# Twelve full expert tiles moved between the steps of the last images in a convolution, attention and mixture-of-experts kernel

### What does this kernel compute?

```python
x = x + conv(group_norm(x))                       # L0
t = to_tokens(x)                                  # (16, 256, 128)
t = t + attention(layer_norm(t))                  # 8 heads of 16, causal, softmax, W_o
# mixture of experts on xf = layer_norm(t), N = 4096 tokens, D = 128, F = 512, E = 8
probs = softmax(xf @ Wr / 2.5)
topk_vals, topk_idx = top_k(probs, 2)             # two experts per token
topk_vals = topk_vals / sum(topk_vals)
w = zeros((N, E)).at[arange(N)[:, None], topk_idx].add(topk_vals)
for e in range(E):
    h = gelu(xf @ W1[e] + b1[e])
    out = out + w[:, e:e+1] * (h @ W2[e] + b2[e])
x = from_tokens(t + out)
```

### What does the change do?

The first twelve tiles hold only full tiles that the rows of images 0 to 9 fill whatever the routing (5,120 rows in 8 lists leave at least 12 full tiles). Their table is made in slot 66, and they wait only for the stores of those images. The tiles are cut in halves: from slot 71 on, each engine issues one half of a tile's work behind its work of the slot, so nine halves, from half 0 on, stand in slots 73 to 81, and the rest after the slots. The second table (tiles 12 to 38) follows behind the last slot. The running counts are summed by TensorE in PSUM along with the positions, in place of GpSimd's additions. Images 10 and 11 are routed at the shorter lag, images 12 and 13 in groups of their own. GpSimd's result buffers grow from 4 to 12, and its stores in the drain are issued in another rhythm. The transposed rows and the result of W2 have one PSUM bank each in place of two. The diff, cut to its core; `x_copy`, `aim`, `y_bias` and `y_scale` on VectorE and the Gelu on ScalarE keep their work and follow the same halves, and the second table takes the tiles already taken off each expert's number:

```diff
-GROUPS = ((0, 2), (2, 4), (4, 6), (6, 8), (8, 10), (10, 12), (12, 14), (14, 15), (15, 16))
-LATE = 12
-YBUF = 4
+GROUPS = ((0, 2), (2, 4), (4, 6), (6, 8), (8, 10), (10, 12), (12, 13), (13, 14), (14, 15), (15, 16))
+LATE, OTHER_BANK = 10, 12
+EARLY_GROUPS = 5
+EARLY = (2 * (GROUPS[EARLY_GROUPS - 1][1] * HW) - E * (SLOT - 1)) // SLOT
+TILE_SLOT = 73
+YBUF = 12
...
-        def x_banks(i):
-            return bank[i % 2][:, 0:SLOT]
+        x_bank, y_bank = bank[0][:, 0:SLOT], bank[1][:, 0:2 * C]
+        hidden_banks = ((bank[2], bank[3]), (o_bank, ln1_bank))
 
         def h_banks(i, f):
-            return bank[4 + 2 * (i % 2) + f // 2][:, (f % 2) * SLOT:(f % 2 + 1) * SLOT]
-
-        def y_banks(i):
-            return bank[2 + i % 2][:, 0:2 * C]
+            return hidden_banks[i % 2][f // 2][:, (f % 2) * SLOT:(f % 2 + 1) * SLOT]
+
+        def route_bank(m):
+            return qk_bank if m >= OTHER_BANK else ln1_bank
...
             eng.wait_ge(tables, 1)
-            eng.wait_ge(rows_stored, 16 * 2 * TILES)
+            eng.wait_ge(rows_stored, 16 * 4 * GROUPS[EARLY_GROUPS - 1][1])
             load_rows(0)
             load_weights(0)
             load_rows(1)
             for i in range(MT):
+                if i + 2 == EARLY:
+                    eng.wait_ge(tables, 2)
+                    eng.wait_ge(rest_stored, 16 * 2 * (TILES - 2 * GROUPS[EARLY_GROUPS - 1][1]))
                 if i + 2 < MT:
                     load_rows(i + 2)
                 if i + 1 < MT:
...
                         eng.indirect_dma_start(out=d_rows, out_offset=bass.IndirectOffsetOnAxis(slot[:, c, i:i + 1], 0),
-                                               in_=rows[:, c, i, :], in_offset=None).then_inc(rows_stored, 16)
+                                               in_=rows[:, c, i, :], in_offset=None).then_inc(
+                            rows_stored if i < 2 * GROUPS[EARLY_GROUPS - 1][1] else rest_stored, 16)
                 stored[0] = end
...
+            def blocks_in(t):
+
+                if t < 4 * B:
+                    return (0, 1, 0, 1)[t % 4]
+                return ((0, 2, 1, 1) if t < TILE_SLOT - 1 else (0, 2, 1, 0))[t % 4]
...
-                if group_at(t, 24, 20) is not None:
-                    count_seen(group_at(t, 24, 20))
-                if slots_ready(t) and t % 4 in ((1, 3) if t < 4 * B else (1, 2, 3)):
-                    store_rows(slots_ready(t) - 1, 1)
+                if slots_ready(t) and blocks_in(t):
+                    store_rows(slots_ready(t) - 1, blocks_in(t))
+                if t == TILE_SLOT + 5:
+                    send_rows(0)
+                    sent = 1
...
+                if t >= TILE_SLOT - 1:
+                    tile_half(t - TILE_SLOT)
+
+            def tile_half(half):
+
+                if half % 2 == 0 and half // 2 + 1 < MT:
+                    gelu(half // 2 + 1)
+                elif half == -1:
+                    gelu(0)
...
-                base_bc = base[:, :].rearrange("p (o e) -> p o e", o=1).broadcast_to(over(t, E))
-                eng.tensor_tensor(posf[:, t, :], ln1_bank[:, 0:n * E].rearrange("p (t e) -> p t e", e=E),
-                                  base_bc, ALU.add).then_inc(pos_read, 1)
+                counted = route_bank(GROUPS[g][0])
+                run_bc = run[:, g:g + 1, :].broadcast_to(over(t, E))
+                eng.tensor_tensor(posf[:, t, :], counted[:, 0:n * E].rearrange("p (t e) -> p t e", e=E), run_bc, ALU.add)
+                eng.tensor_tensor(run[:, g + 1, :], counted[:, n * E:(n + 1) * E], run[:, g, :], ALU.add).then_inc(pos_read, 1)
...
+            def first_table():
+
+                eng.wait_ge(pos_read, EARLY_GROUPS)
+                link(eng.tensor_tensor(count[:, :], run[:, EARLY_GROUPS, :], base[:, :], ALU.subtract))
+                tiles_of(count[:, :], full_steps, full)
+                prefix(full, ends)
+                expert_of(early, ends)
+                link(eng.tensor_tensor(part_n[:, early, :], past[:, early, :], over_tiles(full[:, 0:E - 1], early), ALU.mult))
+                link(eng.tensor_reduce(t_first[:, early, 0], part_n[:, early, :], X, ALU.add))
+                link(eng.tensor_tensor(t_local[:, early, 0], tile_no[:, 0:EARLY], t_first[:, early, 0], ALU.subtract))
+                link(eng.tensor_scalar(t_row[:, early, 0], t_local[:, early, 0], float(SLOT), None, ALU.mult))
+                eng.tensor_copy(where[:, 0, early], t_expert[:, early, 0])
+                eng.scalar_tensor_tensor(where[:, 1, early], t_expert[:, early, 0], float(N), t_row[:, early, 0], ALU.mult,
+                                         ALU.add).then_inc(tables, 1)
...
+            def second_counts():
+
+                eng.wait_ge(pos_read, len(GROUPS))
+                link(eng.tensor_tensor(count[:, :], run[:, len(GROUPS), :], base[:, :], ALU.subtract))
+                eng.tensor_tensor(dcount[:, 0:E - 1], count[:, 1:E], count[:, 0:E - 1], ALU.subtract)
+                tiles_of(count[:, :], above_steps, ntiles)
+                link(eng.tensor_tensor(ntiles[:, :], ntiles[:, :], taken[:, :], ALU.subtract))
+                prefix(ntiles, ends)
...
+                if t == 4 * B + 2:
+                    first_table()
+                if t == 4 * B + 5:
+                    tiles_taken()
+                if t >= TILE_SLOT - 2:
+                    tile_half(t - TILE_SLOT)
...
+            second_counts()
+            tile_half(LAST_SLOT + 1 - TILE_SLOT)
+            second_table()
+            for half in range(LAST_SLOT + 2 - TILE_SLOT, 2 * MT):
+                tile_half(half)
...
-                eng.wait_ge(seen_done, t.stop)
+                n = t.stop - t.start
+                eng.wait_ge(r_keep, g + 1)
                 wait(eng, lg_read, issued["logits"])
                 wait(eng, res_copied, min(t.stop // 2 + 9, B))
                 wait(eng, pos_read, g)
                 issued["positions"] += 1
-                out = ln1_bank[:, 0:(t.stop - t.start) * E]
-                mm(out, below[:, :], keep[:, t, :].rearrange("p t e -> p (t e)"), start=True, stop=False)
-                mm(out, all_ones[:, :], seen[:, t, :].rearrange("p t e -> p (t e)"), start=False, stop=True).then_inc(r_pos, 1)
+                out = route_bank(GROUPS[g][0])
+                mm(out[:, 0:n * E], below[:, :], keep[:, t, :].rearrange("p t e -> p (t e)"), start=True, stop=False)
+                mm(out[:, n * E:(n + 1) * E], all_ones[:, :], keep[:, t.stop - 1, :], start=False, stop=False)
+                for k in range(n - 1):
+                    last = mm(out[:, (k + 1) * E:(n + 1) * E].rearrange("p (t e) -> p t e", e=E), all_ones[:, :],
+                              keep[:, t.start + k:t.start + k + 1, :].broadcast_to([128, n - k, E]), start=False,
+                              stop=(k == n - 2))
+                last.then_inc(r_pos, 1)
...
+            def x_transpose(i):
+                eng.wait_ge(x_in[i % XBUF], 16 * (i // XBUF + 1))
+                wait(eng, max_done, 4 * B)
+                if i:
+                    eng.wait_ge(x_copied, i)
+                for h in range(2):
+                    last = eng.transpose(x_bank[:, h * 128:(h + 1) * 128], xrow[:, i % XBUF, h, 0:C], ident[:, :])
+                last.then_inc(xt_done, 1)
+
+            def up(i):
+                eng.wait_ge(x_copied, i + 1)
+                eng.wait_ge(w_in[i % WBUF], 16 * (i // WBUF + 1))
+                if i == 0:
+                    eng.wait_ge(exp_done, 4 * B)
+                if i == 1:
+                    eng.wait_ge(o_taken, B)
+                    eng.wait_ge(lg_read, OTHER_BANK)
+                    eng.wait_ge(pos_read, groups_before(OTHER_BANK - 1))
+                if i >= 2:
+                    eng.wait_ge(gelu_done, i - 1)
+                for f in range(FC):
+                    last = mm(h_banks(i, f), wpack[:, i % WBUF, f * 128:(f + 1) * 128], xT[:, i % 2, :], start=True, stop=True)
+                last.then_inc(up_done, 1)
+
+            def down(i):
+                eng.wait_ge(gelu_done, i + 1)
+                if i:
+                    eng.wait_ge(y_biased, i)
+                for h in range(2):
+                    for f in range(FC):
+                        last = mm(y_bank[:, h * C:(h + 1) * C], g_sb[:, i % 2, f, h * 128:(h + 1) * 128],
+                                  wpack[:, i % WBUF, F + f * C:F + (f + 1) * C], start=(f == 0), stop=(f == FC - 1))
+                last.then_inc(down_done, 1)
+
+            def tile_half(half):
+
+                i = half // 2
+                if half < 0:
+                    x_transpose(half + 2)
+                    if half == -1:
+                        up(0)
+                elif half % 2 == 0:
+                    if i + 2 < MT:
+                        x_transpose(i + 2)
+                    if i + 1 < MT:
+                        up(i + 1)
+                else:
+                    down(i)
...
```

(179 more changed lines are left out.)

102 lines of the change are left out of this document (46 added, 56 removed).

### Where does the old version spend its time?

The page is one execution under the profiler, slowest core; times in us unless marked ns, Lnnn a source line. Parts: engine busy times, 40 slices in busy tenths (PEclk is TensorE's granted clock), DMA queues, the critical chain, the costliest instruction groups (busy, mean ns, idle before and its releaser), DMA issues.

```text
span 544.3 us, 9202 instructions
## 1 busy us (share of the span) xinstructions
PE 409.1 (75%) x2906; PEld 326.1 (60%) x2906; DVE 262.2 (48%) x929; ACT 212.7 (39%) x479; POOL 208.7 (38%) x356
## 2 busy tenths in 40 slices
PE   0718356988988899898989731129999999999724
PEld 0307245666666666666766521018999999999712
DVE  5876443345446565656653345402434434434334
ACT  1074214455555555554535311004343443443302
POOL 5701110002222254455535546712454454554500
PEclk9968766899999999999979855558999999999955
DMA  8997445355433454554500001146677777776288
GB/s 308 421 419 289 116 122 165 76 156 126 109 108 85 120 133 138 138 139 136 138 23 32 31 16 34 49 138 205 227 241 215 241 232 222 242 230 213 74 212 261
DMA packets 62529, 89.52 MB, mean 164 GB/s; under 512 B 5968, under 2 KB 53008, under 8 KB 60432
## 3 DMA queue, kind: packets, MB, share of 16 engines
q1 hardware_dynamic: 57712, 79.15, 48.4%
q0 software_dynamic: 4544, 9.38, 5.2%
q10 hardware_dynamic: 224, 0.40, 0.2%
HBM read 47.68 MB, written 41.22 MB: 163 GB/s over the span
## 4 chain that ended last, share of the span: by engine, by line
PE 56%; DVE 16%; DMA 8%; issue 7%; SPq 4%; POOL 4%; ACT 3%; POOLq 0%; ACTq 0%
PE banks L1256 13%; PE banks L1247 12%; PE banks L1121 5%; PE banks L1101 4%; PE banks L1084 3%; PE banks L1096 3%; DMA max_rows<-max_row 3%; POOL expert_rows L479 3%; SPq L365 2%; DVE scratch L694 2%; PE banks L1107 2%; DMA qk_parts_list<-qk_parts 2%; DVE neg_blk L776 2%; PE banks L1238 2%; PE banks L1138 1%
## 5 line engine op out<-in xcount | busy, mean ns | idle before, releaser
L776 DVE TENSOR_REDUCE neg_blk<-banks 128x6 f32<-128x768 f32 x64 | 61.2, 956 | 98.0 <-PE banks L1101 97.9
L505 POOL DMA_INDIRECT expert_out<-scratch,target x78 | 74.6, 957 | 87.0 <-DVE target L973 74.0
L609 ACT ACTIVATE scratch<-banks,wpack 128x256 f32<-128x256 f32 x156 | 61.0, 475 | 80.4 <-PE banks L1247 80.4
L574 ACT ACTIVATE probs<-banks 128x768 f32<-128x768 f32 x64 | 51.8, 810 | 78.7 <-PE banks L1107 78.1
L1256 PEld LDWEIGHTS banks<-wpack,scratch 128*128 128x128 f32 x624 | 75.6, 192 | 3.0 <-ACT scratch L609 1.0
L1256 PE MATMUL banks<-wpack,scratch 128*128 128x128 f32 x624 | 76.1, 275 | 0.6 <-ACT scratch L609 0.6
L1247 PE MATMUL banks<-scratch,wpack 128*128 128x256 f32 x312 | 75.8, 387 | 0.0
L479 POOL DMA_INDIRECT expert_rows<-rows,slot x64 | 63.0, 984 | 23.7 <-issue 16.8
L1247 PEld LDWEIGHTS banks<-scratch,wpack 128*128 128x128 f32 x312 | 57.7, 195 | 6.5
L962 DVE TENSOR_TENSOR scratch<-banks,wpack 128x256 f32<-128x256 f32 x39 | 16.5, 424 | 86.0 <-PE banks L1256 86.0
L1121 PE MATMUL banks<-probs,v_sb 128*32 128x256 f32 (+1 forms) x512 | 55.3, 338 | 2.9 <-ACT o_sb L579 2.9
(11 more groups left out here) (201 smaller groups left out, 665.9 us busy)
## 6 DMA issues: line engine op xcount, KB each, us to landing
wpack<-in_wpack SPq DMA_DIRECT2D x39, 578.0 KB, 3.8
expert_rows<-wpack SPq DMA_DIRECT2D x1, 16640.0 KB, 43.4
qk_parts_list<-qk_parts SPq DMA_DIRECT2D x48, 256.0 KB
q_st<-qk_parts_list SPq DMA_DIRECT2D x32, 192.0 KB, 3.5
k_st<-qk_parts_list SPq DMA_DIRECT2D x32, 192.0 KB, 4.5
scratch<-expert_rows SPq DMA_DIRECT2D x39, 130.0 KB, 3.2
scratch<-expert_out SPq DMA_DIRECT2D x16, 256.0 KB, 5.4
x_res<-in_x SPq DMA_DIRECT2D x8, 256.0 KB, 5.6
```

Of the source, the lines that this page charges most:

```text
L505: eng.indirect_dma_start(out=d_y, out_offset=bass.IndirectOffsetOnAxis(target[:, i % YBUF, h:h + 1], 0), in_=yw[:, i % YBUF, h, :], in_off ...
L574: eng.activation(probs[:, v % 2, :, :], t_pair[:, :, 0:384], ACT.Exp).then_inc(exp_done, 1)
L609: last = eng.activation(g_sb[:, i % 2, f, :], h_banks(i, f), ACT.Gelu_apprx_tanh, bias=wpack[:, i % WBUF, PACK - FC + f:PACK - FC + f + 1])
L776: eng.tensor_reduce(neg_blk[:, n % 2, s, :, :], s_pair[:, :, 0:384].rearrange("p a (b c) -> p a b c", b=3), X, ALU.max, negate=True).then_ ...
```

### How long did it take before?

| | us |
|---|---|
| median of 3 runs | 547.36 |
| lowest and highest run | 546.46, 549.08 |
| the profiled execution's own time | 546.01 |
| span of its profile | 544.3 |
| TensorE (matmul) busy | 409.1 (75%) |
| VectorE busy | 262.2 (48%) |
| ScalarE busy | 212.7 (39%) |
| GpSimd busy | 208.7 (38%) |

### What was predicted before the run?

A chain, not work, was taken as the limit where the change acts, then TensorE: drain to 352 us, 128 us of tiles to 480, 30 behind them, span 510; 3 to the median, 513, shaded to 510 (498 to 525).

### Faster or slower?

Run time went down by 4.7%.

| | before | after |
|---|---|---|
| median, us | 546.65 (10 runs) | 521.37 (10 runs) |
| lowest and highest, us | 544.40, 549.08 | 517.54, 522.78 |
| span of the profile, us | 544.3 | 521.9 |

The ratio is 0.9527, with a 95% interval of 0.9494 to 0.956: the changed kernel is faster by 25 us. 510 us were forecast, with a range of 498 to 525. The profiled execution of the changed kernel took 523.61 us, 2.2 us more than the median of its runs, so its trace shows a somewhat slow run.

The account below looks back on a forecast made before the run.

Parts of the forecast that it names:

- Between attention and the tiles a chain is the limit, and TensorE is idle: Between attention's last matmuls (311.59 us) and the first expert transpose (365.17 us), TensorE was put at 4.96 us busy of 10.
- Tile 0 can start near 312 us: At the end of attention: loads of tiles 0 to 11 no longer wait for the chain, so tile 0 starts near 312 us.
- From there the drain with its nine halves takes until 352 us: Last images' routing: the chain alone runs from 312 to about 350 us; with nine tile halves in it, to 352 us.
- By then 4.5 tiles are done, and 34.5 take 128 us: Tile stage: 4.5 tiles done by 352 us; the other 34.5, at 3.7 us each, take 128 us, to 480 us.
- The second table and the 24 stores end before tile 12 is due: Behind the drain: the second table and 24 stores should end before tile 12 needs them.
- The stretch behind the last tile stays 30 us: End of the kernel: the stretch from about 514 to 544.3 us before the change stays 30 us.
- 3 us off, since GpSimd no longer counts and stores start sooner: Final shading of the whole time, from 513 to 510 us, for GpSimd no longer counting and stores starting sooner.
- 3 us between the span and the median time: Whole kernel: 3 us added to the 510 us span to get a median time of 513 us.
- The way to the other side: Mixed slots: TensorE at half clock, steps wait for halves, tile 12 for stores; 552 us. Slower by over 0.5%: 0.02.

### Why was the forecast right in its direction and 11 us short?

The cause of the gain is that the first twelve of 39 tiles no longer wait for the routing and the stores of the last six images. It has two halves, and the runs separate them. With all tiles again waiting for the full table and the last store, and the rest of the change in place, the kernel took 546.9 us, a ratio to the kernel before of 0.9994 (0.9956 to 1.0031). Letting the first twelve start behind the last slot (one of the steps of the last images' drain) brought 533.2 us, a gain of 13.6 us: tiles run while the second table is made and the last rows are stored. Putting halves of the first tiles between the last slots brought 521.4 us, 11.8 us more.

Point by point:

- *Between attention and the tiles a chain is the limit, and TensorE is idle.* Right. With the tiles moved behind the last slot and their old waits put back, the whole gain went. The forecast took 365.17 us for the first tile transposes; that is the second pair, and the first stands at 361.89 us, which changes no term of the sum.
- *Tile 0 can start near 312 us.* This step failed. Its first transposes stand at 328.46 us. I took the time at which attention's last matmuls stood before and assumed that the change left the slots ahead of it alone. It does not: the last of them ended at 328.1 us and not at 312.4, 15.7 us later. The early tiles are not the reason: with the halves behind the slots these matmuls stood at 327.5 us, and with the old waits put back too at 323.6 us, against 311.6 us in the kernel before. Three things are seen in the trace. By 256 us the steady slots are 2.4 us later, of which 1 us was there at 142 us already; the count matmuls stand in TensorE's order there, but no run shows that they cost this. Routing of images 10 and 11 is now in slot 63, and TensorE waits 2.7 us for `neg_max`, which VectorE makes behind that chain. And behind this wait the granted clock is at the lower level, so that what follows takes up to twice as long.

The chain of waits of the changed kernel up to that wait, and TensorE's timeline with the wait itself (`neg_max`, L806):

```profile
295.93 0.20 DVE rt L856
...
299.01 0.20 DVE slot_f L896
299.61 0.38 PE banks L1213 x2
```

```profile
299.61 0.38 PE L1213 MATMUL banks<-ident,neg_max 128*8 128x128 f32 x2 [2.69 <-DVE neg_max L806]
```

and its windows around it, with the clock behind the engines' columns, before the DMA share and GB/s:

```profile
290.00:295.00 5.00, 5.00 (x49) 4.29 (x46) 1.98 (x4) 1.99 (x4) 3.33 (x4) 1.00 0.18 57
295.00:300.00 5.00, 2.31 (x22) 1.28 (x22) 4.36 (x26) 1.69 (x4) 0.00 (x0) 1.00 0.01 1
300.00:305.00 5.00, 5.00 (x26) 4.06 (x27) 0.50 (x4) 0.45 (x2) 1.31 (x4) 0.51 0.02 3
```

  From 300 to 305 us TensorE is at 0.51 of its clock, the level of 1.2 GHz, after having been busy 2.31 of the 5 us before; it passes 26 matmuls instead of 49. The Trainium skill, "TensorE: Matmul & The Clock Gate", Part 1, says that an idle array is gated to 1.2 GHz; the trace agrees in the level, 0.51 behind a wait of 2.69 us. With the groups of images put back as before and all else as changed, the first tile began at 322.8 us and the kernel took 518.3 us (four runs, and the intervals just overlap). From trace to trace that is 5.7 us of the start, and 3 us of the time. But traces of the same work lie up to 4 us apart ahead of the first early load, and with the new groups attention's last matmuls came from 323.6 to 327.5 us, with the old ones in the one trace at 321.5 us. So the regrouping has 2 to 6 us of the later start, and no more than that is shown. The other 10 us were in that run too. How they divide between the count matmuls, the early table and the clock was not taken apart and stays open; no run kept the counting on GpSimd with the tiles early.
- *From there the drain with its nine halves takes until 352 us.* The end was off, 361.6 us for TensorE's last half, but the length was not too short: 40 us were forecast from 312, and it took 33.6 from 328.1. Without halves the same drain ended 7.4 us earlier.
- *By then 4.5 tiles are done, and 34.5 take 128 us.* Near: four tiles and two first halves, five tiles' worth, were done, and the rest went at the forecast rate, but for one term that I left out. VectorE's second table, 3.8 us in one piece ahead of a bias add, empties TensorE for 2.1 us, and the product behind it takes 3.38 us in place of 1.95, at the lower clock. Made in three pieces it left no wait and took the kernel to 517.7 us, 3.7 us less (four runs; the ten of the changed kernel spread over 5 us). The clock's part is not certain: with the old groups of images TensorE waited 2.20 us at the same place, and the product behind it took 2.02 us.
- *The second table and the 24 stores end before tile 12 is due.* Right: the table was ready at 370 us and the last row store went out at 366.64 us, while TensorE was at tile 5.
- *The stretch behind the last tile stays 30 us.* It was 28.8.
- *3 us off, since GpSimd no longer counts and stores start sooner.* Wrong. With the early tiles taken out, the rest of the change together was worth 0.3 us with an interval of about 2 us to either side.
- *3 us between the span and the median time.* Not right either: each run's time is 1.7 us above its own span, and the rest was the profiled run of the kernel before, which was faster than its median. With 1.7 us, and without the 3 us just named, the same working gives 512 us.

The sum of spans: 9.6 us later at the end of the mixed slots, less half a tile's work that was already done (1.9), 3.7 for the table, 1.2 less behind the last tile, and 1.7 that is left over (34 tiles at 3.73 us and not 3.7 are 1.0 of it), make 11.9, from 510 to 521.9. The profiled run is 2.2 us slower than the median, so in medians the same working misses by 9.7 us (521.4 against 511.7). The number put on record, 510 us, misses by 11.4.

The way to the other side, that TensorE stays at half clock through the mixed slots and the twelfth tile then waits for late stores, came true in a small part: the clock was 0.63 and 0.66 from 320 to 340 us, and 1.00 from there to 360 us. The stores were not late, as said above, and no wait of TensorE behind 328 us ended with a load of rows.

### What carries over to other kernels?

Work that is moved into an idle stretch starts when that stretch starts in the new kernel; what the same change puts ahead of it (here a routing chain in front of a maximum that TensorE waits for) has to be costed first, and once more at the lower clock if it opens a gap. Where two streams share in-order engines, a long serial piece on one of them (a 3.8 us table) should be cut into pieces shorter than the slack of the other stream. To split a gain by cause, take it out in steps: first the halves between the slots, then the early wait. The last of these runs tells what the rest of the change is worth. Before a difference of 3 us between two kernels is put down to a cause, look at how far runs of one of them lie apart (here 5 us).

### What did the runs show of the hardware?

TensorE's level fell behind some waits of 2 to 3 us and not behind others. In the changed kernel it waited 2.7 us ahead of 299.61 us and was at 0.51 in the next 5 us, and one wait of 2.1 us ahead of 371.36 us was followed by a group that took 3.38 in place of 1.95 us. Where the gap did not occur, with the table in pieces, the same group took 1.95 us. But with the old groups of images a wait of 2.20 us at the same place was followed by a group of 2.02 us. The level also stayed low without a wait: in that kernel it was 0.50 from 285 to 300 us, with TensorE busy for all of it.

ScalarE had four table loads more, as Gelu and the exponential of routing take turns in the mixed slots. Its timeline in the changed kernel:

```profile
346.79 0.20 ACT L612 ACTIVATE odds<-gap 128x2 f32<-128x2 f32 x1 [3.03 <-DVE gap L871]
347.01 1.28 ACT L620 ACT_TABLE_LOAD   x1
348.31 1.57 ACT L620 ACTIVATE scratch<-banks,wpack 128x256 f32<-128x256 f32 x4
```

From the end of the exponential to the start of the Gelu it is 1.32 us. The Trainium skill, "ScalarE: Activation LUTs", What ACT_TABLE_LOAD costs, gives 1.28 us for the load and 1.38 us for a drain, 2.66 us for a switch; the load agrees, and no such drain stands between these rows, so the measured 1.3 us is what holds here. The loads for the exponential were made while ScalarE had nothing else to do (342.47 us, 3 us of waiting behind it), and none of these four is on the chain of waits.
